# Softmax sums divided beside the attention, and a token's lower expert combined first

## The edit

Each attention step's four rows of sums are gathered into `dens`; for every two steps VectorE takes their reciprocals, which go through memory and are spread over 16 rows for each head, and GpSimd multiplies the values by them. The values of the odd step are moved by four transfers into the unused rows of the even one, so that two steps fill 128 rows and `w_o` (its rows reordered on the host) multiplies `ctxT` directly. The last two steps are treated in the tile loop. Bias and x are added there too, by VectorE. Of a token's two experts, the one with the lower number is now the first; its rows are loaded once the tiles of experts 0 to 6 have been scattered (`first_tiles`, counted in `y_free`), two loads in flight. The other rows are loaded when all is scattered. VectorE weights and adds the first rows, ScalarE weights the second, GpSimd adds them, and the result is stored from `acc`.

```diff
+LANDING = 3
...
+INVERT_AT = 8
+DIVIDE_AT = (4, 5)
...
+    def dens_out(sp, q):
+        sp.wait_ge(ctx_taken, 1 + 2 * (q + 1))
+        if q >= 1:
+            sp.wait_ge(den_in, 16 * q)
+        if q >= 2:
+            sp.wait_ge(inv_set, q // 2)
+        sp.dma_start(dens[:, q % 2, :], keep["ctxT"][HD:P:32, q, :]).then_inc(den_in, 16)
+    def close_up(sp, p):
+        for h in range(4):
+            sp.dma_start(keep["ctxT"][32 * h + HD:32 * (h + 1), 2 * p, :], keep["ctxT"][32 * h:32 * h + HD, 2 * p + 1, :]).then_inc(closed, 16)
+    def inverse_out(sp, p):
+        sp.wait_ge(inv_set, p + 1)
+        for k in range(2):
+            sp.dma_start(scratch["inverse"][p][k:8:2], inverse[:, k, :]).then_inc(inv_out, 16)
+    def inverse_in(sp, p):
+        sp.wait_ge(inv_out, 16 * 2 * (p + 1))
+        sp.wait_ge(closed, 16 * 4 * (p + 1))
+        sp.dma_start(keep["ctxT"][:, 2 * p + 1, :],
+                     scratch["inverse"][p].rearrange("g (a t) -> g a t", a=1).to_broadcast([8, HD, S])).then_inc(inv_in, 16)
+    def invert(dve, p):
+        dve.wait_ge(den_in, 16 * 2 * (p + 1))
+        if p >= 1:
+            dve.wait_ge(inv_out, 16 * 2 * p)
+        dve.reciprocal(inverse[:, :, :].rearrange("p k c -> p (k c)"), dens[:, :, :].rearrange("p k c -> p (k c)")).then_inc(inv_set, 1)
+    def divide(pool, p, half):
+        part = slice(CH * half, CH * (half + 1))
+        wait_apart(pool, inv_in, 16 * (p + 1))
+        pool.tensor_tensor(keep["ctxT"][:, 2 * p, part], keep["ctxT"][:, 2 * p, part], keep["ctxT"][:, 2 * p + 1, part], ALU.mult).then_inc(scaled, 1)
...
@@ -766,12 +811,20 @@
             if has(3):
                 sp.wait_ge(pv_done, PRING + NU * t)
                 load_quad(sp, scratch, heads, *quad(b, hq, 3))
+            if t >= 3 and t % 2 == 1:
+                inverse_in(sp, t // 2 - 1)
+            if t >= 1:
+                dens_out(sp, t - 1)
+            if t >= 2 and t % 2 == 0:
+                close_up(sp, t // 2 - 1)
             if t == B * NQ - 3:
                 sp.wait_ge(pv_done, PRING + NU * t)
                 for e in range(NE):
                     sp.dma_start(keep["w_down"][:, e * DH:(e + 1) * DH], ins["w_down"][:, e * DH:(e + 1) * DH]).then_inc(keep["w_down_in"], 16)
             if t > 0 and has(1):
                 maxima_rows(sp, t + 1, (hq + 1) % NQ)
+            if t >= 2 and t % 2 == 0:
+                inverse_out(sp, t // 2 - 1)
...
+                if t >= 3 and t % 2 == 1 and j in DIVIDE_AT:
+                    divide(pool, t // 2 - 1, DIVIDE_AT.index(j))
...
+            dve.tensor_tensor(lower[:, :], first[0][:, :], first[1][:, :], ALU.max)
+            then(dve.tensor_tensor(higher[:, :], first[0][:, :], first[1][:, :], ALU.min))
+            yield
+            for k, ranked in enumerate((lower, higher)):
+                settled()
+                then(dve.tensor_tensor(chosen[k], rank3, per_expert(ranked[:, :]), ALU.is_equal))
...
+            then(dve.tensor_scalar(keep["first_tiles"][:, :], ends[0:1, NE - 2:NE - 1], float(RR), None, ALU.add))
...
+                if t >= 2 and t % 2 == 0 and p == INVERT_AT:
+                    invert(dve, t // 2 - 1)
...
+        attention["dens_out"](sp, 2 * LAST + 1)
+        attention["close_up"](sp, LAST)
         sp.dma_start(last_weights["w_o"][:, :, :], ins["w_o"]).then_inc(last_weights["in"], 16)
         sp.dma_start(last_weights["bias"][:, :], ins["bo"].partition_broadcast(P)).then_inc(last_weights["in"], 16)
+        attention["inverse_out"](sp, LAST)
+        attention["inverse_in"](sp, LAST)
...
-            if s >= RR - 1:
-                landed(s - RR + 1)
+            if s >= LANDING:
+                landed(s - LANDING)
             scatter(s)
             if s + AHEAD < NST:
                 gather(s + AHEAD)
+            if s in (10, 12):
+                attention["divide"](pool, LAST, (s - 10) // 2)
+        for s in range(NST - LANDING, NST):
+            landed(s)
...
+        def with_bias(n):
+            x = last_weights["x"][:, 2 * n:2 * n + 2, :]
+            dve.wait_ge(last_weights["in"], 32)
+            dve.wait_ge(last_weights["x_in"], 16 * (NT // KT))
+            dve.tensor_tensor(x, x, last_weights["bias"][:, :].rearrange("p (a d) -> p a d", a=1).to_broadcast([P, 2, D]), ALU.add).then_inc(bias_set, 1)
...
+            if s == 4:
+                attention["invert"](dve, LAST)
+            if s >= FIRST_BIAS and (s - FIRST_BIAS) % 3 == 0 and (s - FIRST_BIAS) // 3 < NT // 2:
+                with_bias((s - FIRST_BIAS) // 3)
...
+    LAG = 1
+    IN_FLIGHT = 2
+    w_o, w_in, acc = last_weights["w_o"], last_weights["in"], last_weights["x"]
+    done_w = Room(keep["w_gu"][:, :, :].rearrange("p e h -> p (e h)"))
+    halves = [Room(keep["ctxT"][:, 2 * m + 1]) for m in range(NP // 2)]
+    yk = [[halves[n // 2]([P, 2, D]) for n in range(NP)], [done_w([P, 2, D]) for _ in range(NP)]]
+    proj = before["gu"]
+    loaded = [[sem(f"loaded{k}_{i}") for i in range(NP)] for k in range(2)]
+    out_done = sem("out_done")
+    proj_ready, acc_ready, first_ready, second_ready, pair_done = (sem(name) for name in ("proj_ready", "acc_ready", "first_ready", "second_ready", "pair_done"))
+    flat = lambda a: a.rearrange("p t d -> p (t d)")
     y_rows = [scratch["y"][k * TOK:(k + 1) * TOK].rearrange("(g p) d -> p g d", p=P) for k in range(2)]
     out_rows = out.rearrange("(g p) d -> p g d", p=P)
...
     def on_sync(sp):
...
+        def load(k, n):
+            sp.dma_start(yk[k][n], y_rows[k][:, 2 * n:2 * n + 2, :]).then_inc(loaded[k][n], 16)
+        sp.wait_ge(before["scaled"], NP)
+        sp.wait_ge(before["routed"], 1)
+        first_tiles = sp.value_load(keep["first_tiles"][0:1, 0:1], min_val=RR, max_val=RR + NST)
+        sp.wait_ge(before["y_free"], first_tiles)
+        for n in range(NP):
+            if n >= IN_FLIGHT:
+                sp.wait_ge(loaded[0][n - IN_FLIGHT], 16)
+            load(0, n)
+        sp.wait_ge(before["y_free"], RR + NST)
         sp.wait_ge(before["w_ready"], NST)
...
         for n in range(NP):
...
+            load(1, n)
+        for n in range(NP):
             sp.wait_ge(pair_done, n + 1)
...
+            sp.dma_start(out_rows[:, 2 * n:2 * n + 2, :], acc[:, 2 * n:2 * n + 2, :]).then_inc(out_done, 16)
+        sp.wait_ge(out_done, 16 * NP)
     def on_gpsimd(pool):
...
+        for n in range(NP):
+            pool.wait_ge(first_ready, n + 1)
+            pool.wait_ge(second_ready, n + 1)
+            pool.tensor_tensor(flat(acc[:, 2 * n:2 * n + 2, :]), flat(acc[:, 2 * n:2 * n + 2, :]), flat(yk[1][n]), ALU.add).then_inc(pair_done, 1)
     def on_tensor(pe):
         pe.wait_ge(w_in, 32)
...
+        pe.wait_ge(before["scaled"], NP)
+        pe.wait_ge(before["hT_ready"], NST)
+        for n in range(NP):
             b, p = n // (KT // 2), n % (KT // 2)
...
             if n >= 2:
                 pe.wait_ge(acc_ready, n - 1)
             for t in range(2):
                 for dh in range(DH):
...
+                    last = pe.matmul(proj[:, n % 2, D * t:D * (t + 1)], keep["ctxT"][:, NQ * b + 2 * dh, P * (2 * p + t):P * (2 * p + t + 1)], w_o[:, dh],
                                      start=dh == 0, stop=dh == DH - 1)
             last.then_inc(proj_ready, 1)
...
+    def on_scalar(act):
+        act.wait_ge(before["routed"], 1)
         for n in range(NP):
...
+            act.wait_ge(loaded[1][n], 16)
+            for t in range(2):
+                last = act.activation(yk[1][n][:, t], yk[1][n][:, t], ACT.Copy, scale=keep["weight"][:, 1, 2 * n + t:2 * n + t + 1])
+            last.then_inc(second_ready, 1)
+    def on_vector(dve):
+        dve.wait_ge(before["bias_set"], NP)
+        def total_up(n):
+            dve.wait_ge(proj_ready, n + 1)
+            dve.tensor_tensor(flat(acc[:, 2 * n:2 * n + 2, :]), proj[:, n % 2], flat(acc[:, 2 * n:2 * n + 2, :]), ALU.add).then_inc(acc_ready, 1)
+        def with_first(n):
+            dve.wait_ge(acc_ready, n + 1)
+            dve.wait_ge(loaded[0][n], 16)
+            for t in range(2):
+                last = dve.scalar_tensor_tensor(acc[:, 2 * n + t, :], yk[0][n][:, t], keep["weight"][:, 0, 2 * n + t:2 * n + t + 1], acc[:, 2 * n + t, :], ALU.mult, ALU.add)
+            last.then_inc(first_ready, 1)
         for n in range(NP + LAG):
             if n < NP:
...
+                total_up(n)
             if n >= LAG:
...
+                with_first(n - LAG)
...
-        "w_o": split(L0_attn_Wo),
+        "w_o": np.asarray(L0_attn_Wo).reshape(2, 2, 4, HD, D).transpose(2, 1, 3, 0, 4).reshape(P, DH, D),
```

More of the change, by code:

```diff
@@ L591, in attend @@
     mparts = sb("mparts", [12 * KT, 2, P], BF16)
+    dens = sb("dens", [P, 2, S // 32])
+    inverse = sb("inverse", [P, 2, S // 32])
     ident_b = sb("ident_b", [P, P], BF16)
@@ L601, in attend @@
     past = room([1, NST, NE])
-    first, esum, renorm, guard, sk, slot_f = (room([P, NT]) for _ in range(6))
+    esum, renorm, guard, sk, slot_f, lower, higher = (room([P, NT]) for _ in range(7))
```

(105 more changed lines are left out.)

## What the kernel has to compute

```python
xn = layernorm(x)                               # 4096 tokens x 256
# causal attention with ALiBi, 16 heads of 16
w = softmax((causal(q @ k.T) + slope * (j - i)) / sqrt(16))
attn = (w @ v).reshape(b, s, 256) @ Wo + bo
# mixture of experts on xn: 8 experts, the best 2 for each token
choices = top2(router(xn))
y = linear[e] @ (gelu(gate[e] @ xn) * (up[e] @ xn))   # for both experts of a token
ffn = sum(y * scale[e] * p[e] / (p[e1] + p[e2]))
out = x + attn + ffn
```

## Baseline

| | |
|---|---|
| time, median of 3 runs | 806.51 us (802.89 to 806.6) |
| profiled execution: time, span | 805.12 us, 803.4 us |
| TensorE busy | 769.7 us (96%) |
| VectorE busy | 546.9 us (68%) |
| ScalarE busy | 498.6 us (62%) |
| GpSimd busy | 429.6 us (53%) |
| HBM read, written | 59.30 MB, 30.42 MB |

### One profiled run, no edit

The page is one execution under the profiler, slowest core; times in us unless marked ns, Lnnn a source line. Parts: engine busy times, 40 slices in busy tenths (PEclk is TensorE's granted clock), DMA queues, the critical chain, the costliest instruction groups (busy, mean ns, idle before and its releaser), DMA issues.

```text
span 803.4 us, 18004 instructions
## 1 busy us (share of the span) xinstructions
PE 769.7 (96%) x6316; PEld 482.4 (60%) x6316; DVE 546.9 (68%) x1454; ACT 498.6 (62%) x1064; POOL 429.6 (53%) x560
## 2 busy tenths in 40 slices
PE   4989999999999999999999999989999999999895
PEld 2546554444444444444444444348999999999795
DVE  3448878999999988888888888303333434333587
ACT  2645457877787777777777778883333333333475
POOL 6755541322222446644574453245777777775697
PEclk9999999999999999999999999999999999999998
DMA  8785653402221223222322330028222222222696
GB/s 202 232 261 169 199 185 106 144 29 71 80 82 33 77 79 109 69 68 80 108 78 59 87 127 3 7 65 278 93 92 93 93 93 93 92 93 73 184 261 199
DMA packets 72689, 91.32 MB, mean 114 GB/s; under 512 B 15900, under 2 KB 53404, under 8 KB 72540
## 3 DMA queue, kind: packets, MB, share of 16 engines
q1 hardware_dynamic: 63736, 71.48, 29.7%
q0 software_dynamic: 8864, 18.69, 7.3%
HBM read 59.30 MB, written 30.42 MB: 112 GB/s over the span
## 4 chain that ended last, share of the span: by engine, by line
PE 74%; ACT 5%; POOL 1%; DVE 1%; issue 1%; DMA 1%; DVEq 0%; POOLq 0%; ACTq 0%
PE banks L1079 16%; PE banks L734 15%; PE banks L1237 15%; PE banks L726 13%; PE banks L1246 7%; ACT probs L1017 4%; PE banks L1372 2%; PE banks L1179 2%; PE banks L1355 1%; DMA stacks<-xn_rows,places 1%; PE banks L1362 1%; ACT stacks L1400 1%; DVE junk L688 1%; POOL stacks L1337 0%; DVE stacks L1437 0%
## 5 line engine op out<-in xcount | busy, mean ns | idle before, releaser
L688 DVE CUSTOM_DVE_ANT_0 junk<-banks,mask 128x128 bf16<-128x128 f32 (+7 forms) x512 | 359.4, 753 | 52.7 <-issue 42.6
L1017 ACT ACTIVATE probs<-banks 128x512 f32<-128x512 f32 x576 | 312.2, 609 | 86.8 <-PE banks L734 80.1
L734 PE MATMUL banks<-stacks 105*128 105x512 bf16 (+3 forms) x768 | 198.7, 328 | 2.4 <-ACT probs L1017 0.8
L726 PE MATMUL banks<-stacks 102*128 102x512 bf16 (+3 forms) x768 | 172.9, 326 | 3.1 <-issue 2.4
L818 POOL TENSOR_SCALAR_AFFINE_SELECT probs<-probs 128x512 f32<-128x512 f32 x128 | 80.1, 645 | 90.5 <-ACT probs L1017 90.1
L734 PEld LDWEIGHTS banks<-stacks 105*128 105x128 bf16 x768 | 67.0, 97 | 91.4 <-ACT probs L1017 40.4
L1079 PE MATMUL banks<-probs,ctxT 128*17 128x256 f32 (+2 forms) x1920 | 115.4, 361 | 1.4 <-DVE banks L1000 1.1
L726 PEld LDWEIGHTS banks<-stacks 102*128 102x128 bf16 x768 | 69.6, 97 | 73.2 <-DVE maxima L688 12.4
L1223 DVE TENSOR_TENSOR probs<-banks,probs 128x256 f32<-128x256 f32 x71 | 30.2, 425 | 118.6 <-ACT probs L1195 118.6
L1157 POOL DMA_INDIRECT expert_rows<-stacks,places x71 | 80.5, 1134 | 44.7 <-ACT stacks L1200 44.4
L1195 ACT ACTIVATE probs<-banks 128x256 f32<-128x256 f32 x71 | 27.2, 383 | 98.5 <-PE banks L1237 98.5
(11 more groups left out here) (128 smaller groups left out, 842.7 us busy)
## 6 DMA issues: line engine op xcount, KB each, us to landing
stacks<-qk_parts SPq DMA_DIRECT2D x192, 128.0 KB
qk_parts<-ctxT SPq DMA_DIRECT2D x32, 384.0 KB, 3.3
w_gu<-expert_rows SPq DMA_DIRECT2D x32, 256.0 KB, 3.1
w_gu<-in_x SPq DMA_DIRECT2D x8, 512.0 KB, 5.7
xn_rows<-probs SPq DMA_DIRECT2D x8, 512.0 KB, 4.6
w_gu<-in_w_gu SPq DMA_DIRECT2D x8, 512.0 KB, 4.0
stacks<-in_x SPq DMA_DIRECT2D x4, 1024.0 KB, 12.2
out<-stacks SPq DMA_DIRECT2D x16, 256.0 KB, 2.2
```

The lines of the kernel that those rows point to most:

```text
L688: last = dve.tensor_tensor_reduce(junk[:, n % RING, c:c + w], mpsum[:, slot, c:c + w], keep["mask"][:, S - w:S], 1.0, 3 * NEG, ALU.add, AL ...
L726: last = pe.matmul(mpsum[:, slot, at + c:at + e], qs[hq][0:R_MAX, h, qt * P:(qt + 1) * P], ks[hq][0:R_MAX, h, c:e], start=True, stop=True)
L734: last = pe.matmul(score_bank(("S", n, h))[:, c:c + w], ks[hq][:, h, kt * P:(kt + 1) * P], qs[hq][:, h, q0:q0 + w], start=True, stop=True)
L1017: act.activation(probs[:, u % PRING, h], score_bank(("S", n, h)), ACT.Exp, scale=SCALE).then_inc(exp_done, 1)
```

## A guess before measuring

The prediction took TensorE's projections and the transfers to bound the last stage, both ending near 779 us. From 806.5 it took 21 us for that stage and added 1 us for other work: 786 us, between 780 and 795.

## Timing with the edit

About level: a run takes 0.35% more time than it did.

| | before | after |
|---|---|---|
| median (runs) | 805.32 us (34; 802.89 to 807.5) | 807.95 us (34; 802.98 to 813.77) |
| ratio to before, 95% interval | | 1.0035 (1.0022 to 1.0048) |
| span of the profiled execution | 803.4 us | 805.6 us |

The kernel is 0.35% slower where 2.5% faster was predicted. Two marks divide both spans alike: the last copy of attention values out of the banks (start at 537.68 us before, 552.25 after) and the last scatter of the experts.

A forecast was written before the change was run, and what follows sets the result against it.

The forecast's parts named there:

- The last stage: The stretch from 743.0 to 803.4 us, where the change mainly acts; its end was forecast near 782, 21 us earlier.
- two limits near 35 us: Last stage: TensorE's projections (743 plus 30.1 and some 5 us) and transfers (747 plus 32) both end near 779.
- a chain of 5: Last stage: some 5 us of chain added to TensorE's 30.1 us of projections.
- 260 GB/s: Last stage: estimated transfer rate for the remaining 4.2 MB in and 4.2 MB out, giving 32 us.
- 420 ns: Last stage: row used to size VectorE's addition and two products, some 1.7 us a pair or 27 us.
- The cost beside it: Attention and tile loop: divisions, small transfers, reciprocals and bias additions, put at 1 us together.
- the strongest way to slower: Attention: divisions and transfers ahead of the maxima's rows stall 16 steps by over 1.4 us each; 811 us; slower 0.03.
- The tiles of the experts: Tile loop: its share of the 1 us; bias additions fall where VectorE is 24 of 63 us busy.

## Review

### Why the prediction was wrong

**The main cause.** The change won 18.5 us in the last stage and lost 14.6 us in the attention and 6.1 us in the tiles of the experts. The loss in the attention was one wait, in five steps. The transfer that spreads the reciprocals stood in SyncE's queue behind 12 loads for the next heads, and GpSimd, which works in order, stood at the division until it landed (five times 7.9 to 8.9 us). So it took up the maxima late on which TensorE's next scores depend. With that transfer alone issued ahead of the loads the kernel took 795.15 us instead of 807.95, and the attention ended 11.9 us earlier, with every division and every byte as before.

**The last stage (forecast 21 us shorter, measured 18.5).** The forecast left TensorE only the projections, let half of the expert rows load earlier, and so put two limits near 35 us: 30.1 us of projections behind a chain of 5, and 32 us of transfers. The mechanism was right, as the loads show: with the orders of two transfers changed (below), the last stage took 41.0 us, and 53.1 where in addition no row was loaded early. The size was off: the last addition ended 37.0 us after the last scatter was issued (764.77 to 801.73), 2 us later than forecast, and the end came 3.9 us behind it instead of 2.6.

Two terms were mis-sized. Transfers were put at 260 GB/s; they reached 318 GB/s over 23 us in the kernel that loaded both halves late, and did not bound the shortened stage, in which they ran at 219 GB/s. VectorE's products were put at 420 ns, from a product that reads a bank; the new ones read both inputs from SBUF, and took 798 ns on average where GpSimd was mostly adding beside them, and 540 where it mostly was not. The timeline of the kernel after shows the two engines hampering each other:

```profile
769.91 0.87 DVE L1432 SCALAR_TENSOR_TENSOR stacks<-ctxT,weight,stacks 128x256 f32<-128x256 f32 x2
...
780.47 1.27 POOL L1396 TENSOR_TENSOR stacks<-stacks,w_gu 128x512 f32<-128x512 f32 x1 [0.76 <-DVE stacks L1432]
780.91 1.50 DVE L1432 SCALAR_TENSOR_TENSOR stacks<-ctxT,weight,stacks 128x256 f32<-128x256 f32 x2
...
782.49 1.26 POOL L1396 TENSOR_TENSOR stacks<-stacks,w_gu 128x512 f32<-128x512 f32 x1 [0.76 <-DVE stacks L1432]
```

Two products take 0.87 us when GpSimd idles and 1.50 beside its addition. GpSimd's next addition waits for them, so a pair of token tiles takes 2.02 us (780.47 to 782.49) where TensorE would need 1.9. The Trainium skill, in "SBUF — State Buffer", section "SBUF: two separate sides", says that VectorE and GpSimd share one pair of ports: of a GpSimd instruction that reads SBUF and a VectorE instruction with two SBUF inputs, the one that starts first has the pair to its end, and the other blocks. These rows agree: the products end at 782.41 us, 0.67 us after GpSimd's addition has ended at 781.74. Only some 1.5 us are at stake here (0.12 us in each of 13 pairs), since 30.5 us of projections stand beside it.

**The cost beside it (forecast 1 us, measured 20.7).** This is the step that failed: the forecast put 1 us on all the divisions, small transfers, reciprocals and bias additions in the attention and in the tiles. It was argued from busy time: GpSimd was busy 207 of 460 us in the attention, and the divisions stood at units without a mask. That says whether the divisions fit, and they do: with the transfer issued in time, they and all new transfers cost the attention at most 2.7 us. It says nothing of what they wait for. The argument never asked when the reciprocals land, nor what stands behind the division in GpSimd's order.

The prediction did name divisions and new transfers that stall each of 16 attention steps by over 1.4 us as the strongest way to slower. But it gave slower 3 in 100, and 2 in 100 to within half a per cent, where the result lies. In fact five pairs of steps lost 1.4 to 4.4 us, 13.2 in all. The danger was seen in new transfers queued ahead of the maxima's; what happened is that a new transfer stood behind the loads, and the division that waited for it stood ahead of the maxima on GpSimd.

**Room on GpSimd is a matter of place.** With the divisions moved behind the maxima instead, and the transfer left late, the kernel was no better (806.42 us): they then stood among masks and indirect transfers, and TensorE's weight loads waited 19.8 us for masks, where they wait 6.8 us with the divisions in their old place and the transfer early.

**The tiles of the experts (forecast part of that 1 us, measured 6.1).** The loads of x moved behind the last reciprocals. While they run, a gathered tile lands 6.6 us after its issue instead of 2.7; TensorE stood once for 3.9 us, its clock fell, and the two tiles there took 5.8 us too much. (In the kernel before, with x loaded sooner, it was 1.4.) The other 1.8 us were lost some 30 us later. With x loaded ahead of the reciprocals the ratio to before fell from 1.0035 to 0.9985.

With both orders changed (the spreading transfer ahead of the heads' loads, x ahead of the last reciprocals) the kernel took 792.32 us, and its tiles were still 5.3 us longer than before. About 3 of these us are GpSimd's: busy 0.96 to 1.45 us with each of its two indirect transfers in a tile of 2.87 us, it is put behind by the two divisions of 1.27 us. With these on VectorE the wait near 600 us disappeared and the stretch was 2.2 us shorter; the gain in time (791.91 us) is within the intervals. The rest lies at two waits for rows while x and the last reciprocals are loaded, and x delays the gathered rows in every one of these orders (6.0 to 6.6 us from issue to landing).

### What to carry to other kernels

An instruction added to an engine with idle time can be free only if what it waits for has landed when its turn comes; ask when its input arrives, and what stands behind it in that engine's order. A transfer on a shared queue is issued no sooner than everything ahead of it, and what those transfers wait for holds it up too: issue the small one that somebody waits for before the dozen that nobody needs yet. When work is moved off the last stage, look for the loads that it pushes out of a quiet stretch into a busy one.

### What the runs showed of the hardware

A stop of TensorE that was followed by a fall of its clock cost nearly as much again: after 2.3 us without a matmul the granted clock was 0.79, 0.50 and 0.86 in the next three windows of 2 us; after the 3.9 us wait in the tiles it was 0.78, 0.50 and 0.86. Not every stop brought a fall: in one execution, stops of 2.3 and 2.0 us did and stops of 1.9, 1.2 and 1.1 us did not. This is the likely reason that the kernel with the stops spread over 10.8 us (802.98 to 813.77 in 34 runs), the one before over 4.6. With x loaded first, which keeps the attention's stops, 10 runs spread over 9.2 us; with the divisions moved behind the maxima, which leaves one stop of 1.2 us there, 10 runs spread over 3.4.

Rows gathered by indirect transfers landed 6.0 to 6.6 us after their issue while x was loaded, with some 350 GB/s moved in all, and 2.7 to 2.8 us otherwise.
